# The output bank of probabilities times V placed by the plan, among eight PSUM banks

## The edit

`values` joins the steps that the plan gives a bank, at the first block of each tile; the bank counts as free again when "out low" of that tile is done. `BANKS` rises from 7 to 8, `o_ps` as a tensor of its own goes (the name stays for the last bank), and the fixed need of the preceding tile's "out low" goes too, in the plan and in the wait. Since the plan is made anew from this, the order of the steps and the banks can differ on all engines.

```diff
--- before.py
+++ after.py
@@ -193,7 +193,7 @@
             add("ACT", ("turned high", n, j), key, 49, [("turn", n, j), later(freed >= 0, "values", m, freed - pt_index(max(m, 0), 0))])
             add("DVE", ("turned low", n, j), key, 60, [("turned high", n, j)])
             add("PE", ("values", n, j), key + 113, 70,
-                [("turned low", n, j), ("values low", "V", unit), later(n and j == 0, "out low", n - 1)])
+                [("turned low", n, j), ("values low", "V", unit)])
         key = BEGIN[n + 1] + 150
         add("ACT", ("out high", n), BEGIN[n + 1], 49, [("values", n, nj - 1), later(n, "out", n - 1, 1)])
         add("DVE", ("out low", n), BEGIN[n + 1], 62, [("out high", n)])
@@ -212,6 +212,8 @@
     kind, *which = what
     if kind == "scores":
         return [("exp", *which)]
+    if kind == "values":
+        return [("out low", which[0])]
     if kind == "turn z":
         return [("shift", *which)]
     if kind == "turn h":
@@ -227,8 +229,8 @@
     return [("values low", *which)] if which[0] == "V" else [("rot cos", *which)]
 
 
-FILLING = ("scores", "turn z", "turn h", "logits", "rank", "turn", "out", "project")
-SCORED, BANKS = 4, 7
+FILLING = ("scores", "turn z", "turn h", "logits", "rank", "turn", "values", "out", "project")
+SCORED, BANKS = 4, 8
 
 
 def places(what):
@@ -267,7 +269,7 @@
                 what, key, took, needs, landing = queue[at[e][kind]]
                 if all(need in done for need in needs):
                     ready, place = max([free[e]] + [done[need] + HOP for need in needs]), None
-                    if e == "PE" and kind in FILLING:
+                    if e == "PE" and kind in FILLING and not (kind == "values" and what[2]):
                         found = vacant(what)
                         if not found:
                             continue
@@ -358,8 +360,7 @@
         rrow = sb("rrow", [P, 4, G])
 
         banks = ctx.enter_context(nc.psum_tensor("banks", [P, BANKS, 512], F32))
-        s_ps, ring = banks[:, 0:SCORED], banks[:, SCORED:]
-        o_ps = ctx.enter_context(nc.psum_tensor("o_ps", [P, 512], F32))
+        s_ps, ring, o_ps = banks[:, 0:SCORED], banks[:, SCORED:BANKS - 1], banks[:, BANKS - 1]
 
         f32 = lambda ap: ap.bitcast(F32)
         wsplit_stored = [sem(f"wsplit_stored{n}") for n in range(KV)]
@@ -558,6 +559,8 @@
                         pe.wait_ge(slot_steps, 3 * (which[0] * T + which[1]) + 1)
                     elif kind == "turn":
                         pe.wait_ge(pt_emptied, pt_index(*which) + 1)
+                    elif kind == "values":
+                        pe.wait_ge(olo_done, which[0] + 1)
                     elif kind == "out":
                         pe.wait_ge(sum_done, which[0] * G + (which[1] + 1) * G // 2)
                     elif which[0] == "V":
@@ -611,11 +614,10 @@
             def values(n, j):
                 a, kv = pt_index(n, j), n // T
                 if j == 0:
-                    if n:
-                        pe.wait_ge(olo_done, n)
+                    bank_free("values", n, 0)
                     pe.wait_ge(vlo_done, n // CH + 1)
                 pe.wait_ge(pt_emptied, a + 1)
-                three(o_ps[:, :], lambda f: vbuf[:, kv % 2, f, j, :], lambda f: pt[:, a % 2, f, :],
+                three(bank("values", n, 0), lambda f: vbuf[:, kv % 2, f, j, :], lambda f: pt[:, a % 2, f, :],
                       j == 0, j == n % T).then_inc(pv_done, 1)
 
             def project_out(n, half):
@@ -736,7 +738,7 @@
                 act.wait_ge(pv_done, pt_index(n, n % T) + 1)
                 if n:
                     act.wait_ge(out_filled, 2 * n)
-                act.copy(o_r[:, 0, :], o_ps[:, :]).then_inc(ohi_done, 1)
+                act.copy(o_r[:, 0, :], bank("values", n, 0)).then_inc(ohi_done, 1)
 
             def center(b, t):
                 act.wait_ge(rstd_done, b * 2 + t // CH + 1)
@@ -860,7 +862,7 @@
 
             def out_low(n):
                 dve.wait_ge(ohi_done, n + 1)
-                dve.tensor_tensor(o_r[:, 1, :], o_ps[:, :], f32(o_r[:, 0, :]), ALU.subtract).then_inc(olo_done, 1)
+                dve.tensor_tensor(o_r[:, 1, :], bank("values", n, 0), f32(o_r[:, 0, :]), ALU.subtract).then_inc(olo_done, 1)
 
             def sum_out(n, half):
```

## What the kernel has to compute

```python
q, k, v = (x @ Wq), (x @ Wk), (x @ Wv)      # per head; q and k rotated
scores = einsum('bhid,bhjd->bhij', q, k) * scale
scores = where(causal, scores, min)
attn = softmax(scores, axis=-1)
out = einsum('bhij,bhjd->bhid', attn, v) * head_scale
return out.transpose(0, 2, 1, 3).reshape(b, n, HEADS * DIM_HEAD) @ Wo
```

## Where the time went without the edit

| quantity | value |
|---|---|
| time, median of 3 runs | 2330.07 us (2325.56 to 2334.68) |
| profiled execution: its time, its span | 2320.34 us, 2318.5 us |
| TensorE (PE) busy, share of the span | 1962.5 us, 85% |
| weight loads (PEld) | 1660.5 us, 72% |
| VectorE (DVE) | 1536.3 us, 66% |
| ScalarE (ACT) | 1212.8 us, 52% |
| GpSimd (POOL) | 1202.4 us, 52% |

### Its profile

One profiled execution on the slowest core, in us unless ns is written; L12 is line 12 of the kernel. 1 busy time (PEld: TensorE's weight loads), 2 busy tenths in 40 slices (PEclk: granted clock), 3 DMA queues, 4 the chain that ended last, 5 costly groups with the idle time before them and its releaser, 6 DMA issues. The chain is left out here.

```text
span 2318.5 us, 41239 instructions
## 1 busy us (share of the span) xinstructions
PE 1962.5 (85%) x12005; PEld 1660.5 (72%) x12006; DVE 1536.3 (66%) x3154; ACT 1212.8 (52%) x2891; POOL 1202.4 (52%) x1351
## 2 busy tenths in 40 slices
PE   4499999999999999999999999999999379996000
PEld 3388888888888888888888877888887267775000
DVE  4267777788676768777776777677778424344666
ACT  1355565766555567656565766655566234443000
POOL 0543343588343338853343787333457455553776
PEclk8699999999999999999999999999999789998555
DMA  8321212223021214221221213121212365556443
GB/s 295 107 74 24 73 29 69 70 75 104 21 73 28 69 33 105 47 89 28 64 78 24 85 44 94 28 69 28 69 37 90 102 154 163 161 162 156 137 145 115
DMA packets 131875, 198.24 MB, mean 86 GB/s; under 512 B 43156, under 2 KB 94228, under 8 KB 126744
## 3 DMA queue, kind: packets, MB, share of 16 engines
q1 hardware_dynamic: 90760, 127.84, 19.9%
q0 software_dynamic: 17920, 37.84, 6.4%
q10 hardware_dynamic: 23024, 30.41, 4.0%
HBM read 109.43 MB, written 44.65 MB: 66 GB/s over the span
## 5 line engine op out<-in xcount | busy, mean ns | idle before, releaser
L1003 POOL TENSOR_TENSOR room_plain<-room_plain 128x512 f32<-128x512 f32 x160 | 206.5, 1291 | 580.8 <-DMA room_plain<-room_plain 580.6
L725 ACT ACTIVATE room_probs<-banks,negmax 128x896 f32<-128x896 f32 (+7 forms) x512 | 379.7, 743 | 202.9 <-DVE negmax L846 201.6
L852 DVE TENSOR_TENSOR pt<-banks,pt 128x512 fp32r<-128x512 f32 x576 | 388.0, 685 | 124.6 <-ACT pt L733 121.0
L846 DVE TENSOR_REDUCE negmax<-banks 128x1 f32<-128x896 f32 (+7 forms) x512 | 378.9, 751 | 80.0 <-PE banks L599 74.6
L733 ACT CAST pt<-banks 128x512 fp32r<-128x512 f32 x576 | 331.7, 589 | 189.0 <-PE o_ps L544 102.8
L608 PE MATMUL banks<-ident_sb,room_probs 128*128 128x128 f32 x2304 | 314.2, 273 | 3.1 <-ACT room_probs L725 2.9
L542 PE MATMUL banks<-kbuf,qbuf 128*128 128x512 f32 (+3 forms) x768 | 281.0, 366 | 18.6 <-POOL qbuf L1016 13.2
L608 PEld LDWEIGHTS banks<-ident_sb,room_probs 128*128 128x128 f32 x2304 | 265.2, 141 | 33.3 <-ACT room_probs L725 4.4
L542 PE MATMUL o_ps<-pt,vbuf 128*128 128x512 f32 x576 | 257.8, 448 | 14.9 <-DVE pt L852 13.8
L544 PE MATMUL banks<-kbuf,qbuf 128*128 128x512 f32 (+3 forms) x768 | 265.6, 346 | 0.0
L543 PE MATMUL banks<-kbuf,qbuf 128*128 128x512 f32 (+3 forms) x768 | 265.5, 346 | 0.0
(11 more groups left out here) (193 smaller groups left out, 4578.8 us busy)
## 6 DMA issues: line engine op xcount, KB each, us to landing
room_plain<-room_plain SPq DMA_DIRECT2D x320, 128.0 KB, 2.3
wbuf<-wsplit SPq DMA_DIRECT2D x15, 1536.0 KB, 7.2
ydram<-y ACTq DMA_DIRECT2D x80, 256.0 KB, 2.6
wobuf<-wosplit SPq DMA_DIRECT2D x15, 1024.0 KB, 8.9
room_plain<-in_L_attn_x_dram SPq DMA_DIRECT2D x8, 512.0 KB, 4.1
xagain<-in_L_attn_x_dram SPq DMA_DIRECT2D x32, 128.0 KB
h<-hrow SPq DMA_DIRECT2D x32, 128.0 KB
x<-ysum SPq DMA_DIRECT2D x8, 512.0 KB, 3.3
```

The source lines that it names most:

```text
L725: act.activation(turned_from(n, h, 0, w), scored(s, 0, w), ACT.Exp, bias=negmax[:, s % 8:s % 8 + 1], scale=1.0, accum_out=lsum[:, n % 4, h ...
L846: dve.tensor_reduce(negmax[:, s % 8:s % 8 + 1], scored(s, 0, w), AX_X, ALU.max, negate=True).then_inc(max_done, 1)
L852: dve.tensor_tensor(pt[:, a % 2, 1, :], bank("turn", n, j), f32(pt[:, a % 2, 0, :]), ALU.subtract).then_inc(pt_emptied, 1)
L1003: pool.tensor_tensor(swapped[:, r % 2, :], swapped[:, r % 2, :], sin_sb[:, c * CW:(c + 1) * CW], ALU.mult).then_inc(sin_done, 1)
```

## Measured

The kernel now needs 1.1% more time.

| | before | after |
|---|---|---|
| time, median | 2329.81 us (2325.56 to 2334.68) | 2359.57 us (2354.53 to 2363.47) |
| profiled execution: time, span | 2320.34, 2318.5 us | 2358.59, 2356.7 us |
| PE busy | 1962.5 us (85%) | 1979.6 us (84%) |

The ratio on record is 1.0108, with a 95% interval of 1.0089 to 1.0127, which is 25 us; the two medians stand 29.8 us apart (1.28%). So the change costs some 25 to 30 us. The profiled execution of before was a short one for its kernel (2320.34 us against a median of 2329.81), so the two spans differ by more than the medians do.

What follows compares the result with a forecast made beforehand. The prediction took TensorE to set the pace from 300 to 1800 us, its 32.8 us of idle time bounding the gain. It reckoned 2330.1 - 2.6 - 3 = 2324.5 us and predicted 2325 us, within 2304 to 2343.

Steps and rivals of the forecast that it cites:

- the added competition for banks: In attention, an accumulation holds one of eight banks for its whole tile, sometimes a score bank; total unchanged, no time charged.
- PE sets the pace, and that its 32.8 us of idle time bound what can be won: From 300 to 1800 us, TensorE sets the pace; its 32.8 us of idle time bounds the gain from better placing.
- 2.6 us of waits for the second copy out go away: At a tile's first values matmul, PE's wait for the previous tile's second copy (`o_r`) goes: 2.6 us in 7 times.
- the new order takes 3 us off the wait for the transposed probabilities (`pt`): In attention, the new order saves an estimated 3 us, a quarter to a third of PE's 10.7 us wait for `pt`.
- The strongest rival: Values and scores alternate more: some 200 more at 0.09 us cost 18 us, about 2345 us; slower by over 0.5%: 0.19.
- the sum of 2324.5 us: Whole kernel: 2330.1 us less 2.6 us for the removed wait and 3 us for the new order.

## Review

### Why the prediction was wrong

The prediction was 2325 us (2304 to 2343), within 0.5% of before; the time was 2359.57 us, a ratio of 1.0108 to before.

**The main cause.** The program uses eight PSUM banks, and only four of them can hold scores, the products of queries and keys that come before the softmax. The change let each tile's accumulation of probabilities times V (the values steps) take any bank. In the plan 51 of 128 took a score bank, where one stays for 8 to 9 us and a scores step for 3.1 us. Scores are what TensorE (PE) can do while it waits for a tile's softmax and copies. With score banks held, 41 scores steps had to follow an accumulation's copy out, and in the trace 8.7 us of PE's idle time came before scores that was not there before. With the accumulations limited to the four other banks, and all else of the change left in, that wait was gone, PE's idle time from 300 to 1800 us fell from 48.4 to 33.3 us (32.8 us before), and the kernel took 1.0013 times the time before.

**The step that failed: the added competition for banks was put at nothing.** The prediction named the mechanism, an accumulation that holds one of eight banks for its whole tile, sometimes one of the four of the scores, and dismissed it because the total of banks is the same. The sum has no term for it. The banks aren't alike: one use (scores) is limited to four of them, the other uses are not, and in tiles of five or more column blocks a scores step needs two of the four at once. A count of banks hides this; what matters is how long each use holds a bank of the scarce kind. The charge of 20 for borrowing a score bank is small beside the plan's 8 to 9 us (800 to 900 units) for an accumulation. What this term came to: 11.2 us more idle time behind held banks in the plan, and nearly the whole of the 25 to 30 us on the chip, by the ratio of 1.0013 without it.

**The step that PE sets the pace, and that its 32.8 us of idle time bound what can be won**: right, and one-sided. The bound holds for a gain. Nothing bounds a loss at this figure, and idle time grew by 15.6 us.

**The step that 2.6 us of waits for the second copy out go away**: wrong, and readable beforehand. The row of this wait names `banks` as what PE writes, while the values steps of the kernel before wrote `o_ps`. Its line is that of a helper that issues the first matmul of values, scores and out steps alike (an out step multiplies the copied sum by Wo). Grouped by what is read, all 2.6 us belong to out steps, which need that copy as data. Not one values step waited for the old bank in that stretch, so the wait that was removed was worth nothing. The same wait is there after the change, at 2.7 us. With the wait for the preceding tile's copy out put back, on top of the shared banks, the kernel still took 1.0098 times the time before.

**The step that the new order takes 3 us off the wait for the transposed probabilities (`pt`)**: wrong in sign. It rose from 10.7 to 15.8 us. Held-up scores can't be the whole reason, since it was 18.8 us with the accumulations kept off the score banks, at almost the time of the kernel before. Why it rose stays open.

**The strongest rival, more alternations between kinds of matmul for about 2345 us**: not what came. The first matmul of a values step took 448 ns in the mean before and 445 after, and the order in the source has fewer changes of kind on PE (1652 for 1682). Its 18 us give 2348 us on top of before, or 2342.5 us on top of the sum of 2324.5 us. And 475 ns was the median of that first matmul, with 387 ns the shortest, so that by the prediction's own reading half or more of the values steps had already come behind other work.

**Sum.** The plan in the source is 19.6 us longer, with the same PE work and more idle time; the chip took 25 to 30 us more. The 5 to 10 us between them stay open. In its profile the kernel after lost 7.0 us to three falls of the granted clock that the kernel before didn't have, which would fill that gap, but the record doesn't bear it out. With the old wait put back the kernel lost 1.8 us to the clock and was 23.7 us slower than before; with the other steps kept out of the eighth bank it lost 7.0 us and was 6.8 us slower. And the profiled execution of the kernel after had a mean granted clock of 0.930, the other three 0.932 to 0.933, with times on both sides of its own (2354.53 to 2363.47 us against 2358.59). The falls are a part of that one profile; that they are a part of the cost is not shown.

**What stays open.** That only accumulations in score banks cost isn't so: with values in banks 6 and 7 only, none was there, and the kernel took 1.0060 times the time before, with turns (transposes of the probabilities) pushed onto the score banks and scores waiting for them. And with all 128 accumulations in score banks the ratio was 1.0125, too near to 1.0108 to show a cost that grows with their number.

### What to carry to other kernels

Before a dedicated buffer joins a pool, compare how long each user holds one and which users can go nowhere else; a long tenant should be kept off the places that only the pacing work can use. Where a schedule is fixed in the source, its own end for the old and the new kernel is worth a look first: here it named the slower kernel each time but once (a variant that it put level and that was 6.8 us slower), within 7 us for the six variants and 5 to 10 us short for the change. Before pricing a wait on a shared helper line, split it by what the instructions read and write.

### What the runs showed of the hardware

In the kernel after, the granted clock fell from 2.4 to 1.2 GHz (1.00 to 0.50 in windows of 2 us) at about 942 us. PE had been busy for 34.87 of the 38 us up to 938 us, then waited for 1.99 us, and had been back at work for about 1 us when the clock fell. This fall cost 1.8 us of full clock, nearly as much again as the wait. Another one, in a wait of 3.60 us, cost 3.4 us. These are the stretches of 2 us around that second one:

```profile
1403.00:1405.00 2.00, 0.93 (x7) 0.72 (x6) 1.15 (x3) 0.17 (x2) 0.62 (x1) 1.00 0.00 0
1405.00:1407.00 2.00, 0.00 (x0) 0.00 (x0) 0.00 (x0) 0.12 (x1) 1.84 (x6) 0.72 0.00 0
1407.00:1409.00 2.00, 1.46 (x7) 1.47 (x8) 0.00 (x0) 1.38 (x5) 1.43 (x3) 0.50 0.00 0
1409.00:1411.00 2.00, 2.00 (x11) 2.00 (x10) 0.71 (x2) 2.00 (x6) 1.92 (x3) 0.50 0.00 0
1411.00:1413.00 2.00, 2.00 (x12) 1.95 (x11) 1.56 (x6) 0.23 (x1) 0.56 (x1) 0.57 0.32 68
1413.00:1415.00 2.00, 2.00 (x16) 1.74 (x14) 1.93 (x6) 1.37 (x5) 1.27 (x2) 1.00 0.52 137
```

PE is busy again from 1407.5 us on, but at the lower level until about 1413. The kernel before had a wait of 2.5 us on `hrow` between 1360 and 1380 us and kept its clock, so the length of a single wait doesn't decide it:

```profile
PE banks L646 <- ACT hrow L768: 2.5, 1, 2.5
1360.00:1380.00 20.00, 17.52 (x105) 14.14 (x103) 14.93 (x31) 12.75 (x27) 16.73 (x24) 1.00 0.21 47
```

The Trainium skill, "TensorE: Matmul & The Clock Gate", section "A second HAM failure mode: psum-queue depth-cycling", tells of a kernel whose cycling through PSUM banks left short idle times between groups of matmuls, and whose clock went back and forth between its two levels. The trace here doesn't show that pattern. It has three falls in 1500 us, each with one longer wait just before or around it (1.99, 3.60 and 2.30 us), and the first two of these waits were for data (`pt`, and `hrow`, which PE transposes) and not for a bank.
